# Overlapping the first batches of the third stage with the end of the second, and four buffers for the expert outputs

## The edit

- Stage C's batch 0 is normalised on VectorE inside stage B's step for batch 15, and turned on TensorE before stage B's step 16. The Q, K and V products of batch 0 and the turning of batch 1 stand in TensorE's program between stage B's turning of the hidden rows of batch 15 and that batch's last product. The three engines no longer wait for all of stage B before stage C; the wait for `s_xB, B` stands before the first attention output instead. The loads of keys wait for the hidden products and the turning of batch 15's predecessor.
- The PSUM banks of stages C and D, and the values `vc` in the third arena, are placed elsewhere.
- The expert outputs have four buffers in place of two, so that a load waits for no addition. The additions of groups 0 to 2 still stand in pieces 20 to 22; that of group 3 stands behind the low part of piece 23 in place of ahead of it.
- The output of the last group is stored in two halves, the first once its two batches are done.
- The wait between the two small steps that invert the softmax sum uses the same semaphore as their result, counted twice.

```diff
@@ -171,6 +171,7 @@
         first.at = 0
         wd_hi = first([NDN, D], F16)
         wd_lo = first([NDN, D], F16)
+        xs_at = first.at
         xs = first([KEPT, ROW])
         xsT = first([2, 4, P], F16)
         gt = first([2, I])
@@ -181,7 +182,8 @@
         rows_at = first.at
         rows = first([B, ROW])
         first.at = rows_at
-        ye = first([2, GROUP, TOP, D])
+        first.at = xs_at
+        ye = first([NG, GROUP, TOP, D])
         second = Arena("second_arena", 2 * WGU)
         w1 = second([2, INNER])
         w2 = second([8, D])
@@ -194,13 +196,17 @@
         h1 = third([INNER])
         h2 = third([2, INNER])
         parts_at = third.at
+        hr_at = third.at
         hr = third([2, INNER])
         hT = third([2, 8, P], BF16)
         third.at = parts_at
         parts = third([2, 2, SLOTS, D], BF16)
         third.at = 0
         kTc = third([2, 2, D])
+        xc_at = third.at + 2 * 2 * D
+        third.at = hr_at
         vc = third([2, 2, D])
+        third.at = xc_at
         xc = third([2, D])
         xcT = third([2, 2, P])
         qTc = third([2, 2, P])
...
@@ -383,7 +388,7 @@
         s_yt = sem("tile_down_done")
         s_yts = sem("tile_output_stored")
         s_yw = [sem(f"tile_outputs_scattered_{u}") for u in range(AHEAD)]
-        s_ye = [sem("expert_outputs_loaded_even"), sem("expert_outputs_loaded_odd")]
+        s_ye = [sem(f"expert_outputs_loaded_{g}") for g in range(NG)]
         s_xE = sem("expert_outputs_added")
         s_xlo = sem("xT_lo_stored")
         s_hu = sem("up_taken")
...
@@ -464,21 +468,20 @@
         psHT = pair[2][:, :]
         psYB = bank[6]
 
-        psTx, psTp, psQK, psV, psO, psSc, psYC = bank[0:7]
-
-        psTd = bank[7]
-        psWm = bank[7]
-        psG, psU, acc = bank[4:6], bank[6:8], pair[1][:, :]
+        psQK, psV, psSc, psTd, psO, psTp, psYC, psTx = bank
+
+        psWm = psTd
+        psG, psU, acc = [psTx, psQK], [psV, psSc], pair[2][:, :]
 
         GU_PIECE, DN_PIECE = 2 * WGU // 8, NDN * D // 8
 
         row_scr = nc.dram_tensor("row_scratch", (B, P, D), F32).ap()
         sort_scr = nc.dram_tensor("sort_scratch", (NT * P, ROW), F32).ap()
         y_scr = nc.dram_tensor("y_scratch", (B * P * TOP + NT * P, D), F32).ap()
-        psXt = [bank[u].bitcast(F16)[:, 0:512] for u in range(2)]
-        psHt = [bank[2 + u].bitcast(F16)[:, 0:512] for u in range(2)]
-        psGU, psYt = bank[4:6], bank[6:8]
-        psRank = bank[0]
+        psXt = [t.bitcast(F16)[:, 0:512] for t in (psTd, psYC)]
+        psHt = [t.bitcast(F16)[:, 0:512] for t in (psO, psTp)]
+        psGU, psYt = psG, psU
+        psRank = psTd
 
 
 
@@ -621,7 +624,8 @@
             sp.dma_start(sort_scr[:, 0:D].rearrange("(t p) n -> p t n", p=P),
                          zrow[:, :].unsqueeze(1).to_broadcast([P, NT, D])).then_inc(s_zero, 16)
 
-            sp.wait_ge(s_xB, B)
+            sp.wait_ge(s_h, B)
+            sp.wait_ge(s_hT, B - 1)
 
             def load_keys(at):
                 if at.rep >= 2:
@@ -655,13 +659,11 @@
                   .then_inc(s_xl[t % AHEAD], 16)
 
             def load_outputs(g):
-                if g >= 2:
-                    sp.wait_ge(s_xE, TOP * (g - 1))
                 first = g * GROUP * P * TOP
-                sp.dma_start(ye[:, g % 2, :, :, :].rearrange("p b k n -> p b (k n)"),
+                sp.dma_start(ye[:, g, :, :, :].rearrange("p b k n -> p b (k n)"),
                              y_scr[first:first + GROUP * P * TOP, :]
                              .rearrange("(b s k) n -> s b (k n)", b=GROUP, k=TOP))\
-                  .then_inc(s_ye[g % 2], 16)
+                  .then_inc(s_ye[g], 16)
 
             sp.wait_ge(s_wlo, 8)
             for odd in range(2):
@@ -678,9 +680,16 @@
             for g in range(NG):
                 sp.wait_ge(s_yD, g + 1)
                 sp.wait_ge(s_xE, TOP * (g + 1))
-                sp.dma_start(out[GROUP * g:GROUP * g + GROUP].rearrange("b s d -> s b d"),
-                             x_all[:, GROUP * g:GROUP * g + GROUP, :]).then_inc(s_out, 16)
-            sp.wait_ge(s_out, 16 * NG)
+                first, last = GROUP * g, GROUP * g + GROUP
+                if g == NG - 1:
+                    half = first + GROUP // 2
+                    sp.dma_start(out[first:half].rearrange("b s d -> s b d"),
+                                 x_all[:, first:half, :]).then_inc(s_out, 16)
+                    sp.wait_ge(s_yD, g + 2)
+                    first = half
+                sp.dma_start(out[first:last].rearrange("b s d -> s b d"),
+                             x_all[:, first:last, :]).then_inc(s_out, 16)
+            sp.wait_ge(s_out, 16 * NG + 16)
 
 
         @block.gpsimd
@@ -1022,10 +1031,7 @@
 
             act_b(At(-1, 0))
             act_b(At(-1, 1))
-            steps(act, act_b, 0, B + 1, 4, 4)
-
-
-            act.wait_ge(s_xB, B)
+            steps(act, act_b, 0, B, 4, 4)
 
             flat = lambda t: t.rearrange("p a b -> p (a b)")
 
@@ -1093,6 +1099,7 @@
                       .then_inc(s_xdTs, 1)
 
             act_c(At(-1, 0))
+            act_b(At(B // 2, 0))
             act_c(At(-1, 1))
             steps(act, act_c, 0, B + 3, 4, 4, 8, lambda: act.wait_ge(s_d0, PD_SCALES))
 
@@ -1389,11 +1396,8 @@
 
             step_b(At(-1, 0))
             step_b(At(-1, 1))
-            steps(pe, step_b, 0, B + 2, 4, 4)
-
-
-            pe.wait_ge(s_xB, B)
-            pe.wait_ge(s_wC, 32)
+            steps(pe, step_b, 0, B, 4, 4)
+
 
             def step_c(at):
                 last, nxt, two = at.plus(-1), at.plus(1), at.plus(2)
@@ -1416,6 +1420,8 @@
                     pe.wait_ge(s_oCs, last.count(1, 1))
                     if last.rep >= 1:
                         pe.wait_ge(s_xC, last.count(1, 0))
+                    else:
+                        pe.wait_ge(s_xB, B)
                     for e in range(2):
                         ins = nc.tensor.matmul(psYC[:, 0:D], oTc[:, e, :], wC[:, 3, e, :],
                                                start=(e == 0), stop=(e == 1))
@@ -1451,6 +1457,8 @@
                         ins = nc.tensor.transpose(psTx[:, c * P:c * P + P],
                                                   xc[:, two.odd, c * P:c * P + P], ident[:, :])
                     ins.then_inc(s_xcT, 1)
+                if at.rep == -1:
+                    step_b(At(B // 2, 1))
                 if nxt.real():
 
                     pe.wait_ge(s_qkCs, nxt.count(1, 1))
@@ -1496,6 +1504,8 @@
                 pe.wait_ge(s_d0, PD_SPREAD)
 
             step_c(At(-1, 0))
+            step_b(At(B // 2, 0))
+            pe.wait_ge(s_wC, 32)
             step_c(At(-1, 1))
             steps(pe, step_c, 0, B + 3, 4, 4, 8, largest_weights)
 
@@ -1923,6 +1933,13 @@
                 ts(stat[:, bass.ds(at.b, 1), :].rearrange("p b d -> p (b d)"), agg[:, :], 0.0,
                    None, ALU.add).then_inc(ready, 1)
 
+            def normal_c(at):
+                dve.wait_ge(s_rsB, at.count(1, 1))
+                if at.rep >= 2:
+                    dve.wait_ge(s_xcT, at.count(1, -1))
+                ts(xc[:, at.odd, :], xb(at), stat[:, bass.ds(at.b, 1), 0],
+                   rstd[:, bass.ds(at.b, 1)], ALU.subtract, ALU.mult).then_inc(s_xc, 1)
+
             def step_b(at):
 
 
@@ -1950,6 +1967,8 @@
                 scale(2, lambda: ts(col(1), nrm[:, at.odd:at.odd + 1], 1e-12, None, ALU.max))
                 if three.real():
                     scale_x(three)
+                if at.rep == B - 1:
+                    normal_c(At(0, 0))
                 scale(3, lambda: nc.vector.reciprocal(col(2), col(1)))
                 if old.real():
                     stats_1(old, s_xB, s_bnB, s_stB)
@@ -2013,16 +2032,10 @@
             step_ab(At(-2, 1))
             step_ab(At(-1, 0))
             step_ab(At(-1, 1))
-            steps(dve, step_ab, 0, B + 2, 4, 4)
-
-
-
-            def normal_c(at):
-                dve.wait_ge(s_rsB, at.count(1, 1))
-                if at.rep >= 2:
-                    dve.wait_ge(s_xcT, at.count(1, -1))
-                ts(xc[:, at.odd, :], xb(at), stat[:, bass.ds(at.b, 1), 0],
-                   rstd[:, bass.ds(at.b, 1)], ALU.subtract, ALU.mult).then_inc(s_xc, 1)
+            steps(dve, step_ab, 0, B, 4, 4)
+            step_ab(At(B // 2, 0))
+
+
 
             def step_c(at):
                 last, nxt, three = at.plus(-1), at.plus(1), at.plus(3)
@@ -2038,17 +2051,17 @@
                       .then_inc(s_qkCs, 1)
                 if last.real():
                     dve.wait_ge(s_yC, last.count(1, 1))
-                    dve.wait_ge(s_rC, last.count(1, 1))
+                    dve.wait_ge(s_rC, last.count(2, 2))
                     nc.vector.scalar_tensor_tensor(xb(last), psYC[:, 0:D], smc[:, last.odd, 3:4],
                                                    xb(last), ALU.mult, ALU.add).then_inc(s_xC, 1)
                 if at.real():
                     dve.wait_ge(s_eC, at.count(1, 1))
```

(21 more changed lines are left out.)

## The computation

```python
# x: (16, 128, 256) f32, ctx: (16, 128, 256)
x = x + tanh(g_xattn[0]) * L0_xattn(layernorm(x), ctx)   # stage A: 16 heads of 8, rotary, softmax
x = x + tanh(g_ffn[0])   * L0_ffn(layernorm(x))          # stage B: 8-bit rows, ternary weights,
                                                         #   256 -> 1024, gelu(gelu(.)), 1024 -> 256
def L1_xattn(x, ctx):                                    # stage C: one head of 256
    q, k_new, v_new = x @ wq.T, x @ wk.T, x @ wv.T
    k, v = concat([ctx, k_new], 1), concat([ctx, v_new], 1)
    return softmax(q @ k.T / 16) @ v @ wo.T
x = x + tanh(g_xattn[1]) * L1_xattn(layernorm(x), ctx)
def L1_ffn(x):                                           # stage D: 8 experts, top 2, and a shared one
    moe = sum_over_top2(weight * (silu(x @ w_gate[e]) * (x @ w_up[e])) @ w_down[e])
    return moe + sigmoid(x @ shared_gate_w) * ((silu(x @ sw_gate) * (x @ sw_up)) @ sw_down)
x = x + tanh(g_ffn[1]) * L1_ffn(layernorm(x))
```

## Baseline

| what | before |
|---|---|
| median of 3 runs | 690.34 us (685.0 to 696.5) |
| the profiled execution | 687.46 us, span 685.7 us |
| busy share of the span | PE 84%, DVE 77%, ACT 59%, POOL 45% |
| last ffn output of stage B (L1369) begins | 370.16 us |
| first scores of stage C (L1461) begin | 380.26 us |
| Q and K products of the first batch, of the second (L1409) | 3.78 us, 1.95 us |
| last arithmetic (L2251) begins | 680.66 us |
| expert outputs of one group, issue to landing (L661) | 5.3 to 7.6 us, 1024 KB each |
| share of the chain that ended last | PE 44%, issue 16%, DVE 12%, POOL 10%, ACT 8%, DMA 8% |

### Profiler output for the unedited kernel

The page is one execution under the profiler, slowest core; times in us unless marked ns, Lnnn a source line. Parts: engine busy times, 40 slices in busy tenths (PEclk is TensorE's granted clock), DMA queues, the critical chain, the costliest instruction groups (busy, mean ns, idle before and its releaser), DMA issues.

```text
span 685.7 us, 15945 instructions
## 1 busy us (share of the span) xinstructions
PE 577.8 (84%) x4775; PEld 355.2 (52%) x4781; DVE 525.7 (77%) x1172; ACT 404.8 (59%) x822; POOL 310.2 (45%) x408
## 2 busy tenths in 40 slices
PE   2459779999999988658775999899799999999994
PEld 2224334343444433235444999789455556777653
DVE  4897779999999989789996689788764446666656
ACT  1338757777877868587994343465343336666621
POOL 3665657777777743421222022134517732444410
PEclk9969999999999999988997999999899999999998
DMA  9725647666666661239911112112222222434356
GB/s 306 229 91 144 163 141 211 189 202 183 189 174 201 202 186 52 78 141 369 245 57 33 31 41 70 46 59 66 76 87 102 94 79 86 126 115 125 97 180 219
DMA packets 78769, 93.99 MB, mean 137 GB/s; under 512 B 14354, under 2 KB 66066, under 8 KB 78066
## 3 DMA queue, kind: packets, MB, share of 16 engines
q1 hardware_dynamic: 68066, 70.14, 34.1%
q0 software_dynamic: 10320, 22.01, 9.8%
q10 hardware_dynamic: 320, 1.05, 0.4%
HBM read 53.21 MB, written 40.78 MB: 137 GB/s over the span
## 4 chain that ended last, share of the span: by engine, by line
PE 44%; issue 16%; DVE 12%; POOL 10%; ACT 8%; DMA 8%; SPq 1%; POOLq 0%; DVEq 0%; ACTq 0%
PE pair L1579 5%; PE pair L1409 5%; PE pair L1530 4%; PE pair L1515 4%; PE bank L1603 4%; PE bank L1515 3%; DMA o_scratch<-first_arena 3%; DVE nmax L1686 2%; PE pair L1435 2%; PE pair L1566 2%; PE bank L1250 2%; PE bank L1420 2%; ACT third_arena L1008 2%; PE pair L1461 2%; DMA second_arena<-in_w 2%
## 5 line engine op out<-in xcount | busy, mean ns | idle before, releaser
L916 ACT ACTIVATE first_arena<-pair 128x512 f32<-128x512 f32 x256 | 138.0, 592 | 47.3 <-PE pair L1200 46.0
L1686 DVE TENSOR_REDUCE nmax<-pair 128x4 f32<-128x1024 f32 x128 | 152.2, 1207 | 14.0 <-PE pair L1208 13.5
L1200 PE MATMUL pair<-first_arena 64*128 64x256 bf16 x512 | 87.6, 279 | 12.7 <-DVE nmax L1686 6.2
L1250 PE MATMUL bank<-first_arena 128*32 128x256 f32 x1024 | 84.2, 401 | 9.5 <-ACT first_arena L923 8.9
L1208 PE MATMUL pair<-first_arena 64*128 64x256 bf16 x512 | 86.2, 285 | 3.1 <-DMA first_arena<-qk_scratch 2.0
L1200 PEld LDWEIGHTS pair<-first_arena 64*128 64x128 bf16 x512 | 34.1, 95 | 68.8 <-ACT first_arena L916 27.8
L868 POOL DMA_INDIRECT y_scratch<-first_arena x39 | 37.5, 962 | 62.5 <-DVE first_arena L2286 62.2
L1110 ACT ACTIVATE third_arena<-pair,wsc 128x512 f32<-128x512 f32 (+1 forms) x24 | 16.4, 686 | 54.6 <-PE pair L1515 54.6
L825 POOL TENSOR_TENSOR rstdd<-vard,half_pow 128x1 f32<-128x1 f32 x16 | 8.8, 551 | 80.3 <-DVE vard L2075 80.3
L1250 PEld LDWEIGHTS bank<-first_arena 128*32 128x32 f32 x1024 | 21.3, 109 | 42.8 <-issue 40.3
L1579 PE MATMUL pair<-second_arena,first_arena 128*128 x234 | 42.0, 314 | 0.7 <-ACT first_arena L1131 0.7
(11 more groups left out here) (239 smaller groups left out, 1441.1 us busy)
## 6 DMA issues: line engine op xcount, KB each, us to landing
first_arena<-qk_scratch SPq DMA_DIRECT2D x16, 1024.0 KB, 5.1
qk_scratch<-third_arena SPq DMA_DIRECT2D x64, 192.0 KB, 3.4
o_scratch<-first_arena POOLq DMA_DIRECT2D x16, 512.0 KB, 3.3
first_arena<-sort_scratch SPq DMA_DIRECT2D x39, 130.0 KB, 2.2
sort_scratch<-zrow SPq DMA_DIRECT2D x1, 4992.0 KB, 40.3
first_arena<-in_wgu SPq DMA_DIRECT2D x1, 4224.0 KB
fourth_arena<-o_scratch POOLq DMA_DIRECT2D x32, 128.0 KB, 3.9
first_arena<-y_scratch SPq DMA_DIRECT2D x4, 1024.0 KB, 5.9
```

Of the source, the lines that this page charges most:

```text
L916: nc.scalar.activation(pT[:, h % 8, :], psST[h % 2][:, :], ACT.Exp, scale=float(HD) ** -0.5).then_inc(s_exp, 1)
L1200: return nc.tensor.matmul(psST[hf][:, c * D:c * D + D], stk[rows, at.four, 1, s, c * P:c * P + P], stk[rows, at.four, 0, s, :], start=True ...
L1250: ins = nc.tensor.matmul(psPV[32 * j:32 * j + 32, (g % 2) * D:(g % 2) * D + D], vst[:, at.odd, c, h, :], pT[:, h % 8, c * D:c * D + D], st ...
L1686: nc.vector.tensor_reduce(nmax[:, at.odd, i, c, :, 2 * j:2 * j + 2], psS[n % 2][:, :].rearrange("p (f h m) -> p f h m", f=2, h=2), AX.X, A ...
```

## A guess before measuring

The prediction took the start of stage C's scores on TensorE, then the closing VectorE chain, to set the end. Gains of 5 + 2.6 + 0.5, about 8 us of 690, gave 682 us, range 675 to 689.

## Timing with the edit

The kernel now needs 1.5% less time.

The kernel after the change takes 678.2 us (median of 19 runs, 675.11 to 684.25); the kernel before 690.28 us (19 runs, 684.53 to 703.72). The ratio is 0.9851, with a 95% interval of 0.9827 to 0.9876, so 10.3 us of 690 (8.6 to 11.9). The ratio compares fast executions alone (3 of the 19 of the kernel before lay more than 1.5% above its fastest), so it gives less than the 12.1 us between the medians. The profiled execution spans 673.3 us in place of 685.7.

The account below looks back on a forecast made before the run.

Parts of the forecast that it names:

- the start of stage C: Between stages B and C on TensorE: first scores begin near 375 us instead of 380.26, 5 us less (3.5 to 7).
- the high case: Start of stage C with TensorE's clock high: scores begin near 373 us, against near 376.7 if it stays low.
- The end: Kernel's end: last update begins at 678.0 instead of 680.66 us, 2.6 us less; the smaller last store gives some 0.5.
- Four loads in a row: Expert-output loads at the end: four in a row on one queue should still deliver the first in time.
- The banks and places: PSUM banks of the changed kernel: the new bank names alone should be worth nothing.
- The middle of stage C: Steps in the middle of stage C: the work of a step stays.
- The way to the other side: TensorE's clock granted differently, some ten us at half speed over later stages: gain eaten, about 695 us.

## Review

### Why the prediction was right, and where its sizes were off

The prediction was 682 us, 8 us less than before, in a range of 675 to 689; measured were 678.2 us and 10.3 us less by the ratio. Its mechanism was right, its largest term was too small.

**The main cause.** Most of the time comes from the start of stage C. Before, every engine waited for the whole of stage B before it began stage C (the barrier), and TensorE came to rest in between: update, statistics, normalisation, turning and its store came one after another, and then the Q and K products (3.78 us) and V (1.91 us) of batch 0 ran at half clock. Take the stretch from the ffn output of batch 13, the third from the last of stage B, to the first scores of stage C. It took 17.55 us before and 11.36 us with the change, in the profiled executions. The change without its end took 5.6 us less than the kernel before (ratio 0.9919, 0.9882 to 0.9956).

**The term that was mis-sized: the start of stage C, forecast at 5 us, measured at 6.2 us in the profiled pair.** The prediction had the scores begin at 373 us if the clock of batch 0's products were high and at 376.7 us if it stayed low, and took 375, near the middle. In all four traces with the early start it was high (Q and K 1.95 to 2.12 us in place of 3.78), so the high case was the one to take. It would have given about 7 us; the measured 6.2 is less because the last hidden rows were turned at the low clock (1.91 us in place of 1.09). An execution of the change without its end, at the full clock throughout, had the stretch at 10.01 us; against that 1.1 us of the 17.55 were themselves a low stretch inside stage B (an estimate from the lengths of its turning, 1.92 against 1.09 us, and from when it began), so the like-for-like gain there is about 6.4 us and not 7.5. By time alone the error is not clear of the noise: the 5.6 us of the run without the end have an interval of 3.0 to 8.1.

What the low clock hung on is seen with the barrier kept. In the three traces in which TensorE stood idle for 2.2 us behind the last product of stage B, Q and K took 3.78 us. When that idleness was filled with five products that nobody reads, they took 2.05 us, V took 1.03, and the stretch fell from 17.55 to 14.62 us; the kernel took 0.36% less (ratio 0.9964, 0.9933 to 0.9996). So about 2.9 us of the cost of the barrier was the 1.2 GHz level of the clock behind the idle stretch. This rests on one trace and a ratio that is only just clear of 1. By starting stage C early the change removes that idle stretch, and none of its four traces has the second low stretch. The low stretch inside stage B, from about 361 to 368 us in the profiled execution, can still come. The Trainium skill, page "TensorE: Matmul & The Clock Gate", section "What's actually happening", says that "the default state is throttled, and activity releases the throttle"; the traces with and without the five products agree (granted clock 0.57 from 368 to 376 us in one that has the idle stretch, 1.00 from 369 to 378 us in the one that fills it).

**Which part of the interleaving carries it.** The change also lets Q, K and V fill TensorE's wait ahead of the last ffn product. With that product put back ahead of them the stretch took 11.31 us at the full clock, 1.3 us more than the 10.01 us with them in the wait (one execution of each). The early normalisation and turning and the dropped barrier therefore give about 5.1 us of the 6.4, with the clock's 2.9 in it, and the filling 1.3.

**The end, forecast at 2.6 + 0.5 us, measured at 2.4 + 0.8.** Before, VectorE's last addition of expert outputs waited 1.06 us for its load. The low part of the last piece stood behind the addition, the last shared product waited for that low part, and the last update waited 1.58 us for the product. With only the end changed the kernel took 3.2 us less (ratio 0.9953, 0.9917 to 0.9988), the last update 2.4 us earlier within its group, and the rest 0.9 us shorter. The prediction gave no shares. They are uneven: with two buffers in place of four and the new order the update came 0.12 us later within its group (0.1 to 0.35 us with the scatter of the load's landing), so the order of the two steps on VectorE is nearly all of the 2.4 us, and the buffers, which the load's wait seemed to call for, are nearly none once it has changed. In the new order the load has the time of one more small step to land. In the old one the buffers could have saved at most the 1.06 us of the wait, an estimate: four buffers with the old order were not run.

**Four loads in a row.** They were said to deliver the first in time, and no addition waited. The loads were issued within 2.5 us and took 5.7 to 13.3 us from issue to landing, where they had taken 5.3 to 7.6. The Trainium skill, page "DMA: Bandwidth & Descriptors", section "Queues, rings and completion order", says that on each DMA engine descriptors are consumed in ring order, though a later one may finish its write before an earlier one. The spread of these landings fits that; it would also fit loads that share the bandwidth (347 and 399 GB/s from 650 to 655 and 655 to 660 us), and no run tells the two apart.

**What was said to be worth nothing.** The banks and places alone gave a ratio of 1.0012 (0.9970 to 1.0055), so no effect is seen, and one of up to 2 us is not excluded. The middle of stage C was said to stay as it was: from the first scores to the last shared group the kernel took 273.73 us before and 273.30 after.

**The way to the other side** was that a shifted clock would take the gain back over the later stages. It did not come in the profiled execution. It exists as scatter: in two profiled executions of variants (the change without its end, and the change with the last ffn product put back) the clock was low for about 3.4 us at the start of the last shared group. That cost each of them 1.7 us on the way to the last update.

**What stays open.** The profiled pair differs by 12.4 us, of which 2.6 us came ahead of anything changed. In the eight profiles, whose code is the same up to there, the first ffn output of stage B began anywhere from 296.9 to 302.8 us, so this is taken for scatter and not for a gain. The places where the change acts account for 9.4 us in the profiled pair and the ratio gives 10.3 (8.6 to 11.9); the microsecond or so between them is within the intervals and was not traced further.

### What to carry to other kernels

A barrier between two pipelined stages can cost more than the chain of small steps behind it: here the products that followed ran at the lower clock, so look at their lengths beside those of the next batch (3.78 against 1.95 us). Letting the next stage's first normalisation and turning overtake the last batch gave most of the gain, and where the barrier stayed, a few products that nobody reads held the clock in the one trace taken. At the end of a kernel, ask first whether an instruction stands ahead of another that a second engine waits for; swapping the two was nearly all of the 2.4 us there, and two more buffers behind it 0.1 to 0.35. Before two traces are compared, see whether both had the low clock in the stretch: here that was 1.1 of an apparent 7.5 us.

### What the runs showed of the hardware

Five useless products of 2.33 us made the kernel with the barrier faster by 0.36% (interval 0.04 to 0.67%), and the stretch with them in it shorter by 2.9 us. The granted clock in identical code was not the same from one execution to the next: turning the last hidden rows took 1.09 us in one and 1.91 us in another. Behind a wait of TensorE of 2.04 to 2.07 us, in the same place of all eight traces, the clock fell in six and stayed full in two. Distances between fixed points were needed beside the times, together with the granted clock of each stretch: the profiled execution of the whole change, with the low clock in stage B, and that of the variant whose last product stood first, at the full clock, show nearly the same stretch (11.36 and 11.31 us), though the variant's order costs 1.3 us.
